# Counting edges with packed places, bank waits on another engine and all support sums ahead of the counts

**Profile.** One profiled execution on the slowest core, in us unless ns is written; L12 is line 12 of the kernel. 1 busy time (PEld: TensorE's weight loads), 2 busy tenths in 40 slices (PEclk: granted clock), 3 DMA queues, 4 the chain that ended last, 5 costly groups with the idle time before them and its releaser, 6 DMA issues.

```text
span 1199.9 us, 18059 instructions
## 1 busy us (share of the span) xinstructions
PE 1042.3 (87%) x5067; PEld 793.9 (66%) x5068; DVE 766.3 (64%) x1378; ACT 605.5 (50%) x927; POOL 367.3 (31%) x379
## 2 busy tenths in 40 slices
PE   5656389379999999999699999949999999997897
PEld 2323277267877677777575555548789999997786
DVE  6443386269998898888632546382276776766755
ACT  1133563079989898899210313153256565564330
POOL 4010120357777777777140101020030000002060
PEclk9666589789999999999699999979999999999899
DMA  6000052688888888887450000025452222201101
GB/s 254 1 1 1 20 214 84 226 255 259 265 257 265 257 263 259 255 263 221 171 215 2 1 0 1 1 105 193 132 149 54 54 54 54 54 1 65 76 19 53
DMA packets 62579, 152.16 MB, mean 127 GB/s; under 512 B 8240, under 2 KB 25392, under 8 KB 62256
## 3 DMA queue, kind: packets, MB, share of 16 engines
q1 hardware_dynamic: 41392, 82.08, 21.1%
q0 software_dynamic: 21120, 69.22, 18.7%
HBM read 130.30 MB, written 20.97 MB: 126 GB/s over the span
## 4 chain that ended last, share of the span: by engine, by line
PE 62%; POOL 14%; DVE 9%; issue 8%; DMA 3%; ACT 2%; SPq 1%; ACTq 0%; DVEq 0%; POOLq 0%
POOL arena L498 14%; PE ps L1008 9%; PE ps L940 7%; PE ps L322 5%; PE ps L324 5%; PE ps L323 5%; PE ps L987 5%; PE ps L996 5%; PE ps L861 4%; DVE arena L1200 3%; PE ps L767 3%; PE ps L934 3%; PE ps L876 2%; PE ps L798 2%; PE ps L824 2%
## 5 line engine op out<-in xcount | busy, mean ns | idle before, releaser
L498 POOL DMA_INDIRECT arena<-messages_dram,src_i x264 | 253.5, 960 | 155.6 <-issue 144.4
L1320 DVE SCALAR_TENSOR_TENSOR msg_lo<-ps,msg_hi 128x1024 fp32r<-128x1024 f32 x132 | 161.2, 1221 | 8.9 <-ACT msg_hi L653 2.7
L644 ACT ACTIVATE ps<-arena 128x1024 f32<-128x1024 f32 x132 | 135.8, 1029 | 29.5 <-DMA arena<-messages_dram,src_i 14.5
L653 ACT ACTIVATE msg_hi<-ps 128x1024 fp32r<-128x1024 f32 x132 | 134.1, 1016 | 7.6 <-PE ps L861 7.4
L861 PE MATMUL ps<-w1e_hi,attr_hi 128*128 128x512 f32 x264 | 109.2, 414 | 32.7 <-ACT ps L644 27.2
L1419 DVE CUSTOM_DVE_ANT_0 arena<-ps,arena 128x1024 f32<-128x1024 f32 x64 | 78.3, 1225 | 83.5 <-PE ps L987 83.3
L1008 PE MATMUL ps<-arena 128*128 128x64 f32 x1024 | 121.3, 272 | 0.0
L713 ACT ACTIVATE arena<-arena,low 128x1024 f32<-128x1024 f32 x64 | 73.4, 1148 | 91.5 <-DVE low L1419 91.5
L1008 PEld LDWEIGHTS ps<-arena 128*128 128x128 f32 x1024 | 119.3, 192 | 0.0
L876 PE MATMUL ps<-msg_hi,oh_edge 128*128 128x512 f32 x264 | 104.8, 397 | 3.0 <-DVE msg_lo L1320 1.8
L861 PE MATMUL ps<-w1e_lo,attr_hi 128*128 128x512 f32 x264 | 104.7, 396 | 0.0
(11 more groups left out here) (282 smaller groups left out, 1932.2 us busy)
## 6 DMA issues: line engine op xcount, KB each, us to landing
arena<-in_attr_t_dram SPq DMA_DIRECT2D x132, 128.0 KB, 3.9
queries_keys_dram<-stage SPq DMA_DIRECT2D x16, 512.0 KB, 2.7
k_h<-queries_keys_dram SPq DMA_DIRECT2D x16, 512.0 KB, 7.0
arena<-messages_dram,src_i POOLq DMA_INDIRECT x264, 4.0
counts_dram<-arena SPq DMA_DIRECT2D x1, 4096.0 KB, 12.1
turned_counts_dram<-arena SPq DMA_DIRECT2D x8, 512.0 KB, 2.6
arena<-counts_dram SPq DMA_DIRECT2D x1, 4096.0 KB, 16.1
q_h<-queries_keys_dram SPq DMA_DIRECT2D x16, 256.0 KB, 5.1
```

Source lines behind the costliest of these rows:

```text
L498: pool.indirect_dma_start(out=gath[:, u, j * D:(j + 1) * D], out_offset=None, in_=p_dram, in_offset=bass.IndirectOffsetOnAxis(ap=src_i[:, ...
L644: act.activation(pair(u), gath[:, u % SLOTS, :], ACT.Copy).then_inc(seeded, 1)
L653: act.activation(msg_hi[:, u % PAIRS, :], pair(u), ACT.Relu).then_inc(hi_set, 1)
L1320: dve.scalar_tensor_tensor(msg_lo[:, u % PAIRS, :], pair(u), 0.0, msg_hi[:, u % PAIRS, :].bitcast(F32), ALU.max, ALU.subtract).then_inc(lo ...
```

**Timings so far.**

| | us |
|---|---|
| median of 3 runs | 1202.09 |
| lowest and highest run | 1196.34, 1203.45 |
| the profiled execution, its own time | 1201.88 |
| its span in the profile | 1199.9 |

**Reference program.**

```python
def _L0_gnn_ref(x, edge_index, weight, bias):
    support = x @ weight
    adj = jnp.zeros((n, n), dtype=x.dtype).at[edge_index[0], edge_index[1]].set(1.0)
    adj = adj + jnp.eye(n, dtype=x.dtype)
    degree = adj.sum(axis=1, keepdims=True)
    d_inv_sqrt = jnp.where(degree > 0, jax.lax.rsqrt(degree), 0.0)
    adj_normalized = d_inv_sqrt * adj * d_inv_sqrt.T
    return adj_normalized @ support + bias

x = _layernorm(x + _L0_gnn_ref(x, edge_index, L0_gnn_weight, L0_gnn_bias))
x = _layernorm(x + _L1_gnn_ref(...))   # messages relu([h[src], e] W1) W2 summed by dst, GRU
x = _layernorm(x + _L2_gnn_ref(...))   # attention over the edges, 8 heads
x = _layernorm(x + _L3_gnn_ref(...))   # x wc + mean of (x wn) over neighbours
```

**Modification.**

- Places: the four places of a group are kept as four bytes of one word. TensorE loads this word once a group and takes each place out with a shift and a mask, where it loaded four registers before.
- Bank waits: SyncE reads which bank a group needs, waits until it is free and counts up one semaphore; TensorE waits for that semaphore at a constant instead of loading the bank's number and waiting at a register's value.
- Order: the hit sum of the plan comes ahead of the support sums, the product for the base ahead of the seeding of the banks, and all eight support sums stand in a row ahead of the count products (ScalarE copies out all eight); none is left among them.
- GpSimd's eight additions of the bias to x move from the plan's time into the loop over the banks.
- End of the stage: the meeting of all engines is replaced by waits for the last bank; the degree sums come in five chunks, of which the last is half the size and shared by ScalarE and VectorE; the last four banks are not zeroed; ScalarE loads the table of the square root at the start.
- Elsewhere: the low part of the first message weight waits for the split of the supports; the low part of the second weight is made by VectorE after the edge stage, and not by GpSimd within it.

The later waits for phases and for split weights change in number accordingly.

```diff
@@ -48,13 +49,14 @@
     BANKS = -(-N // WIDE)
-    CRING, ORING, FIRST = 4, 6, 4
+    CRING, ORING, FIRST = 4, 6, 8
     PASSES = N // SPAN
...
     AGAIN = 9
+    CHUNKS = (0, 256, 512, 768, 896, N)
     H = 8
@@ -190,7 +192,7 @@
         last_i = sb("last_i", [P, NV], I32)
-        place_i = sb("place_i", [P, TILES], I32)
+        place_b = sb("place_b", [P, TILES], U8)
         ready_i = sb("ready_i", [P, GROUPS], I32)
...
@@ -311,7 +312,7 @@
             eng.drain().then_inc(phase, 1)
-            eng.wait_ge(phase, 4 * n)
+            eng.wait_ge(phase, 4 * (n - 1))
 
@@ -354,10 +355,21 @@
             sp.dma_start(w1h_s, w1h_t.rearrange("(k p) n -> p k n", p=P)).then_inc(s_w1h, 16)
+            def gate_round(r):
+
+                sp.wait_ge(tables_set, r + 1)
+                sp.sem_inc(spacer, 1)
+                for g in range(GROUPS):
+                    ready = sp.value_load(ready_i[0:1, g:g + 1], min_val=1, max_val=BANKS)
+                    sp.wait_ge(count_free, ready)
+                    sp.sem_inc(bank_ready, 1)
+            rounds(sp, gate_round, 0, PASSES)
+
             sp.wait_ge(const_set, 6)
...
 
-            sp.wait_ge(phase, 4)
+            sp.wait_ge(main_out, BANKS)
+            sp.wait_ge(tail_added, BANKS - 1)
             sp.dma_start(cnt_dram, cnt).then_inc(s_cnt, 16)
@@ -367,7 +379,7 @@
                     sp.dma_start(p_dram[n * P:(n + 1) * P, :], p_s[:, n % 4, :]).then_inc(s_pw[n % 4], 16)
-            sp.wait_ge(phase, 8)
+            sp.wait_ge(phase, 4)
             for dest, vec in ((mean_s, run_mean), (var_s, run_var), (bn_a, gamma), (bn_b, beta), (brz_s, bih[0:2 * D]),
...
@@ -438,10 +450,10 @@
         def _(pool):
+            pool.memset(ones[:], 1.0).then_inc(const_set, 1)
             pool.memset(ident[:], 0.0).then_inc(pool_step, 1)
...
             pool.iota(end_q[:], pattern=[[1, 1]], base=0, channel_multiplier=1).then_inc(pool_step, 1)
-            pool.memset(ones[:], 1.0).then_inc(const_set, 1)
             pool.memset(eps_s[:], EPS).then_inc(const_set, 1)
@@ -452,15 +464,14 @@
             pool.wait_ge(s_bias, 3 * 16)
-            for i in range(NB):
-                pool.tensor_tensor(xn[:, i, :], xn[:, i, :], b0_s, ALU.add).then_inc(xb_set, 1)
-
             for b in range(BANKS - 1):
...
                 pool.tensor_tensor(cnt[:, :, d], cnt[:, :, d], tails[:, b % 4, :, 0:wide_to], ALU.add).then_inc(tail_added, 1)
+                if b < NB:
+                    pool.tensor_tensor(xn[:, b, :], xn[:, b, :], b0_s, ALU.add).then_inc(xb_set, 1)
 
@@ -470,17 +481,18 @@
 
-            def split(whole, hi, lo):
+            def split(whole, hi, lo, after=None):
 
...
                     n = half_done(pool.tensor_copy(hi[k][:], whole[:, k, :]))
+                if after:
+                    pool.wait_ge(after, NB)
                 for k in range(KD):
...
                         .then_inc(w_split, 1)
-            end_phase(pool, 1)
             pool.wait_ge(s_w1h, 16)
-            split(w1h_s, w1h_hi, w1h_lo)
+            split(w1h_s, w1h_hi, w1h_lo, after=sup_split)
             end_phase(pool, 2)
@@ -502,7 +514,8 @@
             pool.wait_ge(s_w2, 16)
-            split(w2_s, w2_hi, w2_lo)
+            for k in range(KD):
+                pool.tensor_copy(w2_hi[k][:], w2_s[:, k, :]).then_inc(w2_half, 1)
             end_phase(pool, 3)
@@ -551,8 +564,9 @@
 
+            act.wait_ge(const_set, 6)
+            act.activation(root[:, 0:1], eps_s[:], ACT.Sqrt).then_inc(root_set, 1)
             act.wait_ge(seed_mm, 1)
-            act.wait_ge(const_set, 6)
             for b in range(CRING):
@@ -560,7 +574,7 @@
             act.wait_ge(plan_set, 1)
-            quarter = {min(BANKS - 1, (256 * q + 255) // WIDE): q for q in range(4)}
+            chunk = {(CHUNKS[q + 1] - 1) // WIDE: q for q in range(len(CHUNKS) - 1)}
             for b in range(BANKS):
@@ -574,16 +588,16 @@
                 act.wait_ge(main_out, b + 1)
-                act.activation(ps[:, b % CRING, :], zero_s[:, 0:1].broadcast_to([P, 512]), ACT.Copy).then_inc(count_free, 1)
-                if b in quarter:
-                    q = quarter[b]
+                if b < BANKS - CRING:
+                    act.activation(ps[:, b % CRING, :], zero_s[:, 0:1].broadcast_to([P, 512]), ACT.Copy).then_inc(count_free, 1)
+                if b in chunk:
+                    q = chunk[b]
                     act.wait_ge(tail_added, b)
...
                         act.wait_ge(deg_set, q * NB)
-                    for h in range(NB):
-                        act.activation(junk[:, h, :], cnt[:, h, q * 256:(q + 1) * 256], ACT.Sign, accum_out=deg_q[:, h, q:q + 1])\
-                           .then_inc(deg_set, 1)
-            end_phase(act, 1)
+                    for h in range(NB if b < BANKS - 1 else NB // 2):
+                        act.activation(junk[:, h, 0:CHUNKS[q + 1] - CHUNKS[q]], cnt[:, h, CHUNKS[q]:CHUNKS[q + 1]], ACT.Sign,
+                                       accum_out=deg_q[:, h, q:q + 1]).then_inc(deg_set, 1)
 
@@ -597,6 +611,7 @@
                 act.activation(ct_out[:, i % 4, :], ps[:, 0:2, :].rearrange("p a n -> p (a n)"), ACT.Copy).then_inc(ct_set, 1)
+            act.wait_ge(root_set, 1)
             act.wait_ge(deg_sum, 1)
@@ -751,27 +766,28 @@
 
+            pe.wait_ge(const_set, 1)
+            pe.wait_ge(base_set, 1)
+            pe.matmul(ps[:, 7, 0:TILES], ones[0:1, :], dst_f[0:1, :], start=True, stop=True).then_inc(base_mm, 1)
             pe.wait_ge(const_set, 6)
...
             mm.then_inc(seed_mm, 1)
-            pe.wait_ge(base_set, 1)
-            pe.matmul(ps[:, 7, 0:TILES], ones[0:1, :], dst_f[0:1, :], start=True, stop=True).then_inc(base_mm, 1)
 
...
                     pe.wait_ge(s_xt[i // 4], 16)
-                if i >= FIRST:
+                if i >= 4:
                     pe.wait_ge(sup_out, i - 3)
...
 
+            pe.wait_ge(hits_set, 6)
+            pe.matmul(ps[:, 7, 500:506], ones[:], hits[:], start=True, stop=True).then_inc(hits_sum, 1)
             pe.wait_ge(s_w0, 16)
             supports(0)
-            pe.wait_ge(hits_set, 6)
-            pe.matmul(ps[:, 7, 500:506], ones[:], hits[:], start=True, stop=True).then_inc(hits_sum, 1)
             supports(1)
@@ -779,9 +795,11 @@
             supports(3)
+            for i in range(4, NB):
+                supports(i)
 
             pe.sem_inc(count_mm, ORING)
-            where = [pe.alloc_register(f"place_{t}") for t in range(GROUP)]
+            places = place_b[:].bitcast(I32)
 
@@ -789,17 +807,16 @@
                         supports(FIRST + g // 12 - 1)
-                    ready = pe.value_load(ready_i[0:1, g:g + 1], min_val=1, max_val=BANKS)
-                    pe.load(where, place_i[0:1, g * GROUP:(g + 1) * GROUP])
-                    pe.wait_ge(count_free, ready)
+                    packed = pe.value_load(places[0:1, g:g + 1])
+                    pe.wait_ge(bank_ready, r * GROUPS + (g + 1))
                     pe.wait_ge(hot_set, r * GROUPS + (g + 1))
                     for t in range(GROUP):
-                        place = pe.snap(where[t], min_val=0, max_val=CRING * 512 - P)
+                        shifted = packed * 8 if t == 0 else packed >> (8 * t - 3)
+                        place = pe.snap(shifted & 0x7F8, min_val=0, max_val=CRING * 512 - P)
                         mm = pe.matmul(ps_flat[:, bass.ds(place, P)], hot[:, g % ORING, 2 * t, :], hot[:, g % ORING, 2 * t + 1, :],
...
             rounds(pe, count_round, 0, PASSES)
-            end_phase(pe, 1)
 
@@ -808,6 +825,9 @@
                 mm.then_inc(turn_mm, 1)
+            pe.wait_ge(main_out, BANKS)
+            pe.wait_ge(tail_out, BANKS - 1)
+            pe.wait_ge(tail_added, BANKS - 1)
             turn_counts(0)
@@ -898,7 +918,7 @@
 
-            pe.wait_ge(w_split, 2 * KD)
+            pe.wait_ge(w2_split, KD)
             for g in range(2 * KD):
...
@@ -1157,7 +1177,7 @@
                 link(dve.scalar_tensor_tensor(t2, t1, -256.0, t2, ALU.mult, ALU.add))
-                link(dve.tensor_scalar(place_i[:], t2, 8.0, None, ALU.mult))
+                link(dve.tensor_copy(place_b[:], t2))
             count_tables(link)
@@ -1192,7 +1212,7 @@
                 for g in range(GROUPS):
-                    if isinstance(r, int) and g > 12 and g % 12 == 8:
+                    if isinstance(r, int) and g > 12 and g % 12 == 8 and FIRST + g // 12 - 1 < NB:
                         i = FIRST + g // 12 - 1
@@ -1202,12 +1222,18 @@
             rounds(dve, count_round, 0, PASSES)
-            end_phase(dve, 1)
-
-
-            dve.wait_ge(deg_set, 4 * NB)
+
+
+            last = len(CHUNKS) - 2
+            dve.wait_ge(main_out, BANKS)
+            dve.wait_ge(tail_added, BANKS - 1)
+            dve.wait_ge(deg_set, last * NB)
+            for h in range(NB // 2, NB):
+                dve.tensor_scalar(junk[:, h, 0:N - CHUNKS[last]], cnt[:, h, CHUNKS[last]:N], 0.0, 0.0, ALU.is_gt, ALU.add,
```

(27 more changed lines are left out.)

**Effect.** New time over old: 1.0031, so close to no change.

The changed kernel takes 1205.09 us (median of 18 runs, 1202.6 to 1208.86) against 1201.11 us before (18 runs taken beside them, 1196.34 to 1208.13): a ratio of 1.0031, 95% interval 1.0021 to 1.0042. It is 4 us slower, where 1177 us, some 24 us less, were forecast.

A forecast was written before the change was run, and what follows sets the result against it. The prediction took TensorE's instruction stream to bound the edge count: 21 us gained by the count's end, 3 to 4 us behind it, the second weight's split plus or minus 2; together 25 us, 1177 us, 8 in 10 between 1152 and 1201.

The forecast's parts named there:

- the price of a group: Count stage on TensorE: 0.4 to 0.5 us of 1.00 us issue goes; 1.2 us a group, 66 groups in 79 us.
- The rival that was named: Counts: register arithmetic costs what loads did, 1.65 us a group; early sums cost 15+ us; 1214 us; over 1% slower: 0.09.
- Sums ahead of the counts: Before the count stage: eight support sums paid in full, count starts at some 44 us against 37.7, 6 us lost.
- The end of the stage: Between last group and first transpose of counts, 4.3 us: degree sums, phase end, table load leave; 3 to 4 us gained.
- The second weight's low part: Split of the second weight, moved to VectorE: put at plus or minus 2 us.

**Why the forecast of a faster kernel was wrong.**

**The main cause.** The change holds two edits of TensorE's instruction stream that cancel. With the places loaded by one instruction again, and all else as changed, the kernel took 1156.48 us instead of 1205.09: packing the places cost 48.6 us. With the bank wait put back on TensorE, and all else as changed, it took 1246.37 us: moving that wait to SyncE gained 41.3 us. Mean time of a group over the count stage, and the kernel's time:

| | places by one load of four registers | packed places, eight shifts and masks |
|---|---|---|
| bank wait on SyncE | 0.95 us a group, 1156.48 us | 1.67 us a group, 1205.09 us (the change) |
| bank wait on TensorE | 1.63 us a group, 1201.11 us (the kernel before, which also has four sums in the stage) | 2.31 us a group, 1246.37 us |

The trace says where a group's time goes. On TensorE's queue one instruction of a late group follows the other without a wait for another engine; from the start of each row to the start of the next pass (medians in ns, summed over a group):

| of one group | before | the change | change, places loaded | change, bank wait back |
|---|---|---|---|---|
| bank's number: load, check, assertion | 656 | none | none | 647 |
| load of the places or of the packed word | 389 | 358 | 388 | 363 |
| eight shifts and masks | none | 776 | none | 776 |
| wait for semaphores, four addresses, four weight loads | 594 | 566 | 594 | 570 |
| sum | 1639 | 1700 | 982 | 2356 |

These sums come within 40 ns of the median time from one late group to the next (1.67, 1.73, 1.01 and 2.37 us); the means over the stage are lower, since the first groups, and those behind a sum, come in a row.

**The step that failed: the price of a group.** The prediction took 0.4 to 0.5 us off a group, which is 27 to 33 us of the kernel, on the ground that four register loads and a wait at a register's value would go and some shifts would come, and it said that no row prices these one by one. The loads were counted wrongly: the four places came by one load instruction of 330 ns, and the packed word by one of 300, so packing saved 30 ns a group there. The shifts were priced too low: the eight operations that unpack the word take 97 ns each from start to start, 0.78 us; less the 0.03 us of the load and 0.03 us in the address operations, that is the 0.72 us (1.67 - 0.95) a group that the run with loaded places shows. The bank wait alone was worth more than the whole gain forecast: its load, check and assertion took 0.65 us a group. The wait itself cost nothing extra, one semaphore row a group stands in either kernel. A group thus gained 0.65 + 0.03 + 0.03 us and lost 0.78, a net loss of 0.06 to 0.07 us.

The prices were in the trace of the kernel before. It has 66 loads of the places at 330 ns beside 66 loads of the bank's number at 308 ns, so the number of registers hardly counts. It has register arithmetic too, in the edge stage:

```profile
L871 PEldq ALU_OP  x132: 32/32/39, 252.5 to 576.8; - x132
```

These rows are 32 ns long, yet where another register instruction follows, it starts 92 to 93 ns later. Eight operations priced by the length of their rows (0.26 us) would still have made the change look like a gain; by the distance to the next start they come to 0.74 us, and a group comes out a little longer. The idle time ahead of a group fell as forecast, by 0.51 us; what was overlooked is that six of the eight operations stand between the products, which now take 1.24 us instead of 0.65.

**The rival that was named.** The prediction's way to the other side was that register arithmetic costs what the loads did, so that a group stays at 1.65 us, with the sums at the low clock, and 1214 us. A group did stay, at 1.67 us; but the arithmetic did not replace the loads' cost, which hardly changed, it used up what the bank wait's leaving gave. And the sums ran at 3.5 us each, with a granted clock of 1.00 (2.4 GHz) from 25 to 42 us, so that the cost of the row of sums stayed near what the sum of the prediction had.

**Sums ahead of the counts.** Forecast was a start of the count at 44 us, 6 us later than before; it was 42.26, 4.5 us later. That was right, and for the given reason, that sums ahead are paid in full while TensorE's array has time to spare beside its instruction stream. With the four sums back among the counts the stage started at 27.94 us and the kernel took 1196.68 us, 8.4 us less. The four sums cost 14.3 us ahead of the counts and 4.7 us among them. So this part of the change was a loss by itself. The start would have been later still without a gain that the prediction did not name: the plan's tables end on VectorE at 18.75 us instead of 30.95. The hit sum goes out at 10.77 us instead of 16.60, and GpSimd's additions of the bias no longer run beside VectorE's table instructions. The one that writes the places took 1.24 us beside them in the kernel before, and 0.30 us, the same instruction, where the additions stand later (the run with the places loaded). The end of the tables before and after, GpSimd's additions and the table instruction before, and that instruction in the run named:

```profile
30.73 0.22 DVE L1169 SCALAR_TENSOR_TENSOR end_f<-end_f,covered,end_p 128x1 f32<-128x1 f32 x1
...
18.53 0.22 DVE L1189 SCALAR_TENSOR_TENSOR end_f<-end_f,covered,end_p 128x1 f32<-128x1 f32 x1
...
20.33 10.35 POOL L456 TENSOR_TENSOR arena<-arena 128x512 f32<-128x512 f32 x8 [16.70 <-DMA b_s<-in_b_dram]
...
27.10 1.24 DVE L1160 TENSOR_SCALAR place_i<-arena 128x264 int32<-128x264 f32 x1
...
L1179 DVE TENSOR_SCALAR place_i<-arena x1: 297/297/297, 16.5 to 16.5; 128x264 int32<-128x264 f32 x1
```

**The end of the stage.** 3 to 4 us were to be gained between the last group and the first transpose of counts; the gap fell only from 4.34 to 3.27 us. The degree sums and the table load did leave the path, but a branch on TensorE, over the unrolled repeated rounds of the count that are not run, stands there too. The kernel before has it as well, for 3.38 us from 143.92 us on, hidden there by the degree sums, for which TensorE waited until 148.5:

```profile
L332 PEldq COMPARE_BRANCH  x2: 3308/3344/3380, 143.9 to 578.4; - x2
```

So of the 4.34 us only some 1.2 could go while the branch stays. In the changed kernel GpSimd's last addition ends at 152.88 us, VectorE and SyncE go on at 153.0, TensorE at 155.22. With the branch taken out of its code TensorE went on 1.07 us after the last group instead of 3.27; the branch costs 2.2 us there. That its length is the fetching of code from behind the jump is an inference. VectorE's and SyncE's branches over their rounds take 0.05 to 0.07 us, and TensorE's second such branch, at the end of the edge stage, took 3.31 us before and 0.32 us in the changed kernel (TensorE waits for VectorE behind it in both), so a branch is not long by itself. The Trainium skill, in "Runtime: NRT & Kernel Launch", section "Instruction fetch mechanics", says that a taken branch to code outside the fetched window has to fetch it before execution can go on; by that rule such a stall is to be expected, and the row of 3.36 us agrees with it.

**The second weight's low part.** It was put at plus or minus 2 us and gave about 4: the last low part of messages starts 8.6 us after the last gather, against 12.5 before. Two rows of the kernel before show why, a GpSimd subtraction and a VectorE subtraction in the edge stage's tail:

```profile
567.57 4.95 POOL L479 TENSOR_TENSOR w_lo<-arena,w_hi 128x512 fp32r<-128x512 f32 x4
...
567.07 5.74 DVE L1293 TENSOR_TENSOR attr_lo<-arena,attr_hi 128x256 fp32r<-128x256 f32 x1
```

One VectorE subtraction took 5.74 us, until the four of GpSimd were through. In the changed kernel, where GpSimd makes only the high parts there (from 571.99 us, for 2.29 us), such a subtraction takes 0.43 us ahead of them and 0.78 us while they run:

```profile
571.11 0.43 DVE L1319 TENSOR_TENSOR attr_lo<-arena,attr_hi 128x256 fp32r<-128x256 f32 x1 [0.26 <-ACT attr_hi L653]
...
573.78 0.78 DVE L1319 TENSOR_TENSOR attr_lo<-arena,attr_hi 128x256 fp32r<-128x256 f32 x1
```

The Trainium skill, in "SBUF — State Buffer", section "Who interferes with whom", says that a VectorE instruction with two inputs in SBUF contends with a GpSimd instruction that reads SBUF, and calls the pair of ports that they share an exclusive lock. The 5.74 us agree with that. That the 4 us come from there is read from the two traces; no run put this part back alone.

**The sum.** The prediction's 25 us less were 27 us less in the groups, 6 us more ahead of them and 3 to 4 us less behind. In the traces the groups take 2.6 us more (108.5 us from the first to the last, 105.8 before), the start is 4.5 us later, the end of the stage gives 0.5 us back and the end of the edge stage about 4; the profiled executions differ by 3.3 us. The miss in the price of a group is about 29 us, as much as the whole distance from 1177 to 1205.09; the smaller misses nearly cancel.

**What to carry to other kernels.**

Where an engine's instruction stream is the bound, count its instructions and not the registers or the bytes that they bring: one load of four registers is one instruction, and unpacking a word with two operations for each product can cost more than it saves. Take the rows of the register instructions from the trace before any change to such a stream is priced, price each by the time from its start to the next start and not by its own length, and note on which side of the products they stand. Work that fits into an array's idle time beside its stream is cheap there and dear ahead of it; and a meeting of engines that is taken away can lay bare what it had hidden, here a branch that costs 2.2 us.

**What the runs showed of the hardware.**

- A load of four registers from SBUF on TensorE's queue took 330 ns, a load of one 300 to 308 ns.
- A register operation on TensorE's queue shows 36 ns as its own time, yet the next instruction started 97 ns after it (medians over the changed kernel's stage); unpacking with eight of them lengthened a group by 0.72 us.
- A load of a bank's number, its check and its assertion cost 0.65 us a group on TensorE; the same work on SyncE kept up with 0.95 us a group.
- A branch on TensorE over unrolled rounds took 3.36 us; branches at the same place on VectorE and SyncE took 0.05 to 0.07 us.
- Support sums in a row ran at 3.5 us each at a granted clock of 1.00; put back among the counts, two of them took 4.96 and 6.31 us at a mean granted clock of 0.73 (47 to 52 us) and 0.53 (68 to 74 us), and a sum still cost the stage only 1.2 us in the mean.
